# Four buffers for quantised weight pieces, the query-key product row by row, and the last output tile by column halves

### What does this kernel compute?

```python
def _L0_attn_ref(x, Wq, bq, Wk, bk, Wv, bv):     # x: 16384 x 1024
    q = x @ Wq.T + bq;  k = x @ Wk.T + bk;  v = x @ Wv.T + bv
    return softmax(q @ k.T / sqrt(1024)) @ v

def bitlinear(x, W, b):                          # W1: 4096 x 1024, W2: 1024 x 4096
    w_scale = clip(mean(abs(W)), EPS)
    Wq = clip(round(W / w_scale), -1, 1) * w_scale
    x_scale = clip(max(abs(x), axis=-1), EPS)
    xq = round(x * (127 / x_scale)) * (x_scale / 127)
    return xq @ Wq.T + b

x = x + layernorm(_L0_attn_ref(layernorm(x), Wq, bq, Wk, bk, Wv, bv))
x = x + layernorm(bitlinear(gelu(bitlinear(layernorm(x), W1, b1)), W2, b2))
```

### What does the change do?

The change has four parts. The fp8 pieces of the weights go through four buffers instead of two. The second column half of M is computed row by row, each row's eight products together, in the order 4 to 7, 0 to 3, with the evictions and squares of rows and the first two tiles of key transposes placed between. In the first feed-forward tile, the second tile's norm, absolute maximum and rounding come one step earlier. The last output tile is computed by column halves, evicted, normalised, added (on VectorE in place of GpSimd) and stored by halves.

```diff
-        w8 = [at(f"w8{i}", [P, E], F8, R_V + (32 + i) * KIB) for i in range(2)]
+        w8 = [at(f"w8{i}", [P, E], F8, R_V + (32 + i) * KIB) for i in range(4)]
...
                 def weight_fp8(w):                                  # ScalarE
                     a.wait_ge(d_cl, w + 1)
-                    if w >= 2:
-                        a.wait_ge(w8_st[w % 2], 16 * (w // 2))
-                    a.activation(out=w8[w % 2][:], in_=w16[w % 3][:],
+                    if w >= 4:
+                        a.wait_ge(w8_st[w % 4], 16 * (w // 4))
+                    a.activation(out=w8[w % 4][:], in_=w16[w % 3][:],
...
+M_ORDER = (4, 5, 6, 7, 0, 1, 2, 3)
...
+                pe.wait_ge(g_id, 2)                                 # TensorE
+                for n, e_ in enumerate(M_ORDER):
+                    if e_ % 2 == 0:
+                        pe.wait_ge(m_cpd, e_ // 2 + 1)
+                    else:
+                        pe.wait_ge(m_cpa, e_ // 2 + 1)
+                    for d in range(EC):
+                        if n == 0:
+                            pe.wait_ge(wk_ct, EC + d + 1)
+                        mm = pe.matmul(mb[e_][:],
+                                       wq_b[:, d, e_ * P:(e_ + 1) * P],
+                                       wk_b[:, d, 512:1024], start=(d == 0),
+                                       stop=(d == EC - 1))
+                    mm.then_inc(m_mm, 1)
+                    if n == 6:
+                        pe.wait_ge(m_cpd, 6)
+                        pe.wait_ge(m_cpa, 6)
+                        own_keys(0)
+                        own_keys(1)
+
+                pe.wait_ge(g_bq, 1)
+                pe.wait_ge(m_cpa, 8)
...
-                m_squares(0)                                        # ScalarE
+                m_squares(0, 1)
+                m_squares(0, 3)
+                m_evict(1, 1)
+                m_squares(0, 5)
+                m_squares(0, 7)
+                m_evict(1, 3)
                 normalise(0)
+                m_evict(1, 5)
                 normalise(1)
-                m_evict(1)
                 own_keys(1)
+                m_evict(1, 7)
                 own_keys(3)
                 normalise(2)
-                m_squares(1)
+                m_squares(1, 1)
+                m_squares(1, 3)
                 normalise(3)
+                m_squares(1, 5)
+                m_squares(1, 7)
...
+                    if t == 0:                                      # VectorE
+                        quant_x(1)
                     if t < NT_OWN:
                         h_bias(t, 4)
                         h_bias(t, 5)
                         h_max(t, 1)
-                    if t + 1 < NT_OWN:
+                    if 1 <= t and t + 1 < NT_OWN:
                         quant_x(t + 1)
...
-                        if k == 1 and t + 1 < NT_OWN:               # ScalarE
+                        if k == min(t, 1) and t + 1 < NT_OWN:
                             norm_c(t + 1)
-                        if k == 2 and t + 1 < NT_OWN:
+                        if k == min(t, 1) + 1 and t + 1 < NT_OWN:
                             round_x(t + 1)
...
+                for k in range(4):                                  # TensorE
+                    ff_down(NT_OWN - 1, k, (0,))
+                    if k < 2:
+                        turn_h(NT_OWN - 1, k + 2)
+                for k in range(4):
+                    ff_down(NT_OWN - 1, k, (1,))
...
+                def last_out():                                     # VectorE
+                    t = NT_OWN - 1
+                    o, y = ob[t % 2], x2[t % 5]
...
+                    for h in range(2):
+                        cs = slice(h * 512, h * 512 + 512)
+                        v.wait_ge(dn_ck, 4 * t + 4 + 4 * h)
+                        v.scalar_tensor_tensor(
+                            out=o[:, cs], in0=dn[:, cs],
+                            scalar=s2[:, t % 4:t % 4 + 1], in1=b2[:, cs],
+                            op0=ALU.mult, op1=ALU.add).then_inc(d_o, 1)
+                        v.wait_ge(d_o, t + 1 + h)
+                        mm = v.bn_stats(out=f_st[:, 2, h, :], in_=o[:, cs])
+                    done(mm)
+                    v.bn_aggr(out=f_mv[:, 2, :], in_=f_st[:, 2, :, :]
+                              ).then_inc(d_f[2], 1)
+                    v.wait_ge(g_x2, NT_OWN)
+                    for h in range(2):
+                        cs = slice(h * 512, h * 512 + 512)
+                        v.wait_ge(a_on, t + 1 + h)
+                        v.tensor_tensor(out=y[:, cs], in0=o[:, cs],
+                                        in1=y[:, cs], op=ALU.add
+                                        ).then_inc(d_y, 1)
```

More of the change, by code:

```diff
@@ L134, in build_program @@
             (R_G, R_G + 2 * KIB, R_V + 38 * KIB))]
-        w8 = [at(f"w8{i}", [P, E], F8, R_V + (32 + i) * KIB) for i in range(2)]
+        w8 = [at(f"w8{i}", [P, E], F8, R_V + (32 + i) * KIB) for i in range(4)]
         zn = [[at(f"zn0{i}", [P, E], F16, R_X + 2 * KIB * i)
-               for i in range(2)],
+               for i in range(4)],
               [at("zn10", [P, E], F16, R_V + 38 * KIB),
@@ L149, in build_program @@
         m_hi = at("m_hi", [P, 4, E], BF16, R_C)
-        sq_d = at("sq_d", [P, 512], BF16, R_G)
-        sq_a = at("sq_a", [P, E], BF16, R_G + 2 * KIB)
+        sq_d = at("sq_d", [P, 4, 512], BF16, R_G)
+        sq_a = at("sq_a", [P, 512], BF16, R_N)
         gst = at("gst", [P, 8, 4, P], F16, R_P)
@@ L281, in build_program @@
         a_sq = sem("a_sq")
+        d_sq = sem("d_sq")
         d_ft = sem("d_ft")
@@ L336, in build_program @@
         a_w8 = sem("a_w8")
-        w8_st = [sem(f"w8_st{i}") for i in range(2)]
+        w8_st = [sem(f"w8_st{i}") for i in range(4)]
         wv_ld = sem("wv_ld")
@@ L364, in build_program @@
         g_y = sem("g_y")
+        d_y = sem("d_y")
         y_st = [sem(f"y_st{i}") for i in range(5)]
@@ L702, in _ @@
                         ff_columns(1, t + 1)
-                    if t >= 2:
+                    if 2 <= t <= NT_OWN:
                         add_y(t - 2)
@@ L838, in _ @@
                         s.wait_ge(a_w8, w + 1)
-                        s.dma_start(out=w_dst(w), in_=w8[w % 2][:]
-                                    ).then_inc(w8_st[w % 2], 16)
+                        s.dma_start(out=w_dst(w), in_=w8[w % 4][:]
+                                    ).then_inc(w8_st[w % 4], 16)
                     if u == 124:
-                        for i in range(2):
-                            s.wait_ge(w8_st[i], 16 * 32)
+                        for i in range(4):
+                            s.wait_ge(w8_st[i], 16 * 16)
                         s.wait_ge(prod_mm, prod(u - 1, 4))
@@ L879, in store_y, with store_last @@
                                 in_=x2[t % 5][:]).then_inc(y_st[t % 5], 16)
+                def store_last():
+                    t = NT_OWN - 1
+                    for h in range(2):
+                        cs = slice(h * 512, h * 512 + 512)
+                        s.wait_ge(d_y, h + 1)
+                        s.dma_start(
+                            out=y_out[own(t) * P:(own(t) + 1) * P, cs],
+                            in_=x2[t % 5][:, cs]).then_inc(y_st[t % 5], 16)
                 store_zn(NU - 2, 0)
@@ L891, in _ @@
                         load_zl(t + 4)
-                    if t >= 2:
+                    if 2 <= t <= NT_OWN:
                         store_y(t - 2)
+                store_last()
                 for i in range(5):
-                    s.wait_ge(y_st[i], 16 * len(range(i, NT_OWN, 5)))
+                    n = len(range(i, NT_OWN, 5))
+                    s.wait_ge(y_st[i], 16 * (n + (i == (NT_OWN - 1) % 5)))
             @block.tensor
             def _(pe):
[L900 to L926, removed]
                 def own_keys(n):
@@ L940, in own_keys @@
                     mm.then_inc(t0_mm, 1)
+                for d in range(EC):
+                    pe.wait_ge(wq_ct, d + 1)
+                    pe.wait_ge(wk_ct, d + 1)
+                    for e_ in range(EC):
+                        mm = pe.matmul(mb[e_][:],
+                                       wq_b[:, d, e_ * P:(e_ + 1) * P],
+                                       wk_b[:, d, 0:512], start=(d == 0),
+                                       stop=(d == EC - 1))
+                        if d == EC - 1:
+                            mm.then_inc(m_mm, 1)
[5 more added lines that the diff above has]
+                        pe.wait_ge(m_cpa, e_ // 2 + 1)
+                    for d in range(EC):
+                        if n == 0:
+                            pe.wait_ge(wk_ct, EC + d + 1)
+                        mm = pe.matmul(mb[e_][:],
+                                       wq_b[:, d, e_ * P:(e_ + 1) * P],
+                                       wk_b[:, d, 512:1024], start=(d == 0),
+                                       stop=(d == EC - 1))
+                    mm.then_inc(m_mm, 1)
```

(131 more changed lines are left out.)

### What does the profiler show before the change?

One profiled execution on the slowest core, in us unless ns is written; L12 is line 12 of the kernel. 1 busy time (PEld: TensorE's weight loads), 2 busy tenths in 40 slices (PEclk: granted clock), 3 DMA queues, 4 the chain that ended last, 5 costly groups with the idle time before them and its releaser, 6 DMA issues.

```text
span 2580.6 us, 48111 instructions; the slowest of 8 cores (2556.4 to 2580.6 us)
## 1 busy us (share of the span) xinstructions
PE 2488.3 (96%) x14276; PEld 1236.4 (48%) x14276; DVE 1734.1 (67%) x2659; ACT 1477.9 (57%) x1930; POOL 708.2 (27%) x1310
## 2 busy tenths in 40 slices
PE   6999999999999999999999999999999799999997
PEld 3445555555555555444444444444444344444443
DVE  4367777777777776766666667767776555555653
ACT  4446666666666665446556645545553455556653
POOL 2733444434434442301111101111111122222221
PEclk8999999999999999999999999999999899999999
DMA  9525555455455554435655545656656310110000
GB/s 285 160 87 179 170 161 187 157 170 180 157 182 167 162 188 150 155 129 175 223 199 211 208 143 194 215 188 198 201 167 173 124 42 34 42 42 30 37 17 25
DMA packets 126763, 381.65 MB, mean 148 GB/s; under 512 B 18096, under 2 KB 30384, under 8 KB 126384
## 3 DMA queue, kind: packets, MB, share of 16 engines
q1 hardware_dynamic: 106384, 308.31, 35.8%
q0 software_dynamic: 20128, 70.27, 9.0%
HBM read 265.29 MB, written 115.34 MB: 147 GB/s over the span
## 4 chain that ended last, share of the span: by engine, by line
PE 89%; DMA 4%; ACT 3%; issue 2%; SPq 1%; DVE 1%; ACTq 0%; POOLq 0%; DVEq 0%; POOL 0%
PE Z L1063 31%; PE X L981 28%; PE dn L1150 9%; PE up L1132 8%; PE tb L991 8%; DMA w_scr<-w 3%; PE gb L953 2%; PE pj L1108 2%; ACT pb L1756 1%; DMA wk_f<-wk_in 1%; PE mb L911 1%; SPq L863 1%; DMA zn_scr<-zn 0%; ACT pt L1685 0%; PE ts L937 0%
## 5 line engine op out<-in xcount | busy, mean ns | idle before, releaser
L1063 PE MATMUL Z<-vb,pt 128*128 128x512 f16 x4096 | 924.6, 379 | 0.0
L981 PE MATMUL X<-kb,qa 128*128 128x512 f16 x3584 | 844.1, 381 | 2.8 <-DVE cb L1346 1.3
L1063 PEld LDWEIGHTS Z<-vb,pt 128*128 128x128 f16 x4096 | 396.2, 98 | 457.5 <-issue 1.9
L981 PEld LDWEIGHTS X<-kb,qa 128*128 128x128 f16 x3584 | 340.6, 98 | 372.9 <-issue 17.3
L1756 ACT ACTIVATE pb<-cb,nbm,sc 128x1024 f16<-128x1024 f32 x256 | 316.4, 1236 | 277.8 <-DVE nbm L1375 238.6
L1310 DVE SCALAR_TENSOR_TENSOR z_acc<-z_acc,alpha,Z 128x512 f32<-128x512 f32 x480 | 358.1, 746 | 121.2 <-PE Z L1063 112.5
L1685 ACT COPY pt<-tb 128x1024 f16<-128x1024 f16 x256 | 258.9, 1011 | 232.5 <-PE tb L991 232.5
L1132 PE MATMUL up<-w,xqt 128*128 128x512 fp8e4 x1024 | 235.7, 384 | 1.6 <-ACT xqt L1712 1.6
L1150 PE MATMUL dn<-w,hqt 128*128 128x512 fp8e4 x1024 | 225.9, 379 | 0.0
L991 PE MATMUL tb<-ident,pb 128*128 128x128 f16 x2048 | 158.2, 221 | 34.0 <-ACT pb L1756 29.4
L1351 DVE TENSOR_TENSOR cb<-wb,X 128x512 f32<-128x512 f32 x128 | 88.1, 688 | 151.7 <-PE X L981 151.7
(11 more groups left out here) (155 smaller groups left out, 2760.0 us busy)
## 6 DMA issues: line engine op xcount, KB each, us to landing
xst<-x_in SPq DMA_DIRECT2D x64, 1024.0 KB, 6.4
k_scr<-kb SPq DMA_DIRECT2D x64, 896.0 KB, 8.8
kb<-k_scr SPq DMA_DIRECT2D x64, 896.0 KB, 7.8
xn_scr<-vb SPq DMA_DIRECT2D x64, 512.0 KB, 7.2
vb<-xn_scr SPq DMA_DIRECT2D x32, 1024.0 KB, 8.0
wst<-w1t POOLq DMA_DIRECT2D x64, 512.0 KB, 6.4
wst<-w2t POOLq DMA_DIRECT2D x64, 512.0 KB, 5.8
w_scr<-w SPq DMA_DIRECT2D x64, 128.0 KB, 4.4
```

The costliest lines, as they stand in the source:

```text
L981: mm = pe.matmul(bank[:], q[:, a + c, :], k[:, :, c, :], start=(first and c == 0), stop=(last and c == 3), skip_group_check=not first)
L1063: mm = pe.matmul(Z[n % 3][:], pt[i][:, kt, :], vb[:, vslot(bb, kt), cs], start=(kt == 0), stop=(kt == EC - 1))
```

### How long did it take before?

| | |
|---|---|
| time, median of 3 runs | 2578.79 us |
| the profiled execution's own time | 2582.22 us |
| its span (core 0, the slowest) | 2580.6 us |
| spans of the eight cores | 2580.6, 2574.5, 2566.7, 2559.2, 2567.2, 2556.6, 2573.1, 2556.4 us |
| mean granted clock of cores 0 to 7 | 0.987, 0.989, 0.991, 0.991, 0.992, 0.993, 0.988, 0.993 |
| TensorE busy | 2488.3 us (96%) |
| VectorE busy | 1734.1 us (67%) |
| ScalarE busy | 1477.9 us (57%) |
| GpSimd busy | 708.2 us (27%) |

### What happened to the run time?

Faster: a run takes 0.94% less time than it did.

The changed kernel takes 2554.22 us in the median of four runs, beside 2577.76 us for the kernel before on the same chip. The ratio is 0.9906, with a 95% interval from 0.9886 to 0.9925: some 24 us, or 0.9%, faster.

What follows compares the result with a forecast made beforehand. TensorE was taken to bound the kernel nearly everywhere. Fp8 buffers (28 us on core 0, 16 on core 6), feed-forward tile (4), end (2) and start (zero) gave some 29 us less overall: 2550 us, between 2538 and 2564.

Steps and rivals of the forecast that it cites:

- that term: Weight pieces: four fp8 buffers end ScalarE's store waits and TensorE's waits for exponentials; about 28 us on core 0, 16 on core 6.
- The sum: Weight pieces, 1640 to 2000 us: core 0 lost 24.1 us idle and some 5 to the clock; core 6 14.1 and some 3.
- The first feed-forward tile: Earlier norm and rounding remove a 2.2 us wait and most of the slowed clock behind it: about 4 us.
- The last tile: At the end, half-size VectorE addition and early half eviction gain, transposes wait a little more: about 2 us net.
- The start: First row's wait for the last cast and the later sum of squares eat what interleaved transposes give: counted zero.
- The total: Whole kernel: falls by some 29 us to 2550 us; core 0 from 2580.6 to about 2547 us.
- the level of core 6: Core 6 goes from 2573.1 to about 2551 us and may end last.
- The road to no gain: Rounding, copies and loads delay exponentials just as long, start 3 us longer: about 2582 us; chance 0.04 for within 0.2%.

### Why was the prediction right, term by term, and where its terms were off?

**The cause.** The change made the kernel 24 us faster (2577.76 to 2554.22 us), and the number of buffers between ScalarE's fp8 copy of a weight piece and its store to HBM is why. Putting four buffers into the kernel before, and nothing else, took 2554.92 us (ratio 0.9907, interval 0.9888 to 0.9927) beside 2580.45 us for the kernel before in the same runs; three took 2554.71 us; the changed kernel with two buffers took 2576.76 us, which can't be told from the kernel before (ratio 0.9978, interval 0.9953 to 1.0003).

**How a wait off the busiest engine came to cost.** The forecast said that ScalarE's waits for stored pieces, 85.3 us in 13 waits on core 0, held back the exponentials, and that TensorE lost 25.2 us to those. That is what happened. A unit with three pieces and two buffers had to wait inside itself for its own first store; a unit with two pieces did so once on core 0, for 0.64 us. The exponentials stand behind the copies in ScalarE's order, and TensorE needs them for its next transposes. Some 4 us of each wait was slack. Core 3 waited 69.3 us in 12 waits and lost 15.6 us against the 439.5 us that the stretch takes without the waits, which leaves 4.5 us in each wait that cost nothing; core 0 waited 85.3 us in 13 waits and lost 35.9 us, which leaves 3.8 us. Between these two cores nothing more was hidden: core 0 waited 16.0 us longer than core 3 and lost 20.3 us more. That the copies stand ahead of the exponentials is read from the timeline; no run moved them behind.

**The size of that term.** The forecast was 28 us on core 0 and 16 us on core 6. Measured from the first rounding to the last product with the values, core 0 fell from 475.4 to 440.7 us, by 34.7 us, and core 6 from 459.7 to 439.4 us, by 20.3 us. Both were undersized by about a fifth, and the slowed clock is the larger part of that. These are core 0's windows for the stretch, before and after:

```profile
1535.40:2010.80 475.40, 444.43 (x2380) 211.69 (x2379) 345.13 (x509) 244.86 (x344) 78.56 (x184) 0.98 0.62 191
...
1535.30:1976.00 440.70, 436.28 (x2380) 211.07 (x2379) 344.29 (x509) 247.56 (x344) 78.85 (x184) 0.99 0.66 210
```

TensorE's idle time fell by 26.6 us, from 31.0 to 4.4, and its busy time for the same 2,380 products by 8.2 us, which is the clock. The sum had 24.1 us of idle time and some 5 us of clock. On core 6 the fall was 13.4 us of idle time and 6.9 us of clock, where the sum had 14.1 and some 3. The window that the sum used, 1640 to 2000 us, missed 6.8 us of core 0's idle time (4.8 us ahead of it and 2.0 us behind), but 4.4 us of the stretch's idle time stay after the change. Once the waits were gone the eight cores, which had needed 455 to 475 us, all needed 439 to 441 us.

**The first feed-forward tile, 4 us forecast.** This is the step that missed. The forecast counted TensorE's wait of 2.2 us for the second tile's rounding as gone and put nothing for the wait behind it. The 2.2 us are gone, but TensorE's next wait, for ScalarE's copy of the transposed tile (xqt), grew from 1.4 to 1.5 us to 2.9 us on every core. The two together fell by only 0.7 to 0.8 us. Core 1 before the change:

```profile
2036.23 0.61 PE L991 MATMUL tb<-ident,xq 128*128 128x128 f16 x8 [2.17 <-ACT xq L1792]
2038.37 0.61 PE L991 MATMUL tb<-ident,zl 128*128 128x128 f16 x8 [1.53 <-ACT xqt L1712]
```

From the last product with the values to the first ff_down, core 0 went from 57.0 to 49.1 us and core 1 from 55.1 to 56.1 us; the mean fell by 1.7 us, and by 0.8 us in the profile with the old start put back. Core 0's large gain is mostly another wait and the clock behind it. Core 1 after the change, in the timeline of TensorE:

```profile
1993.02 0.61 PE L1017 MATMUL tb<-ident,xq 128*128 128x128 f16 x8 [4.51 <-ACT xq L1883]
1995.25 16.85 PE L1158 MATMUL up<-w,xqt 128*128 128x512 fp8e4 x64 [1.62 <-ACT xqt L1793]
2011.94 0.61 PE L1017 MATMUL tb<-ident,xq 128*128 128x128 f16 x8
2015.47 0.61 PE L1017 MATMUL tb<-ident,zl 128*128 128x128 f16 x8 [2.92 <-ACT xqt L1793]
```

Before its first ff_up this core still waits 4.51 us for the first tile's rounding (3.35 us before), which the change does not touch, and its 64 products then take 16.85 us. Core 0 waited 4.37 us there before and not at all after, and its 64 products went from 16.57 to 14.28 us. What sets that first wait on a core is not shown.

**The last tile, 2 us forecast.** The tail behind the last product fell from 12.3 us to about 9.0 us on every core. More than half of that was paid ahead of it. With the last tile's products cut by column halves, only 8 products cover a transpose and its copy where 16 did, and the layer norm of the tile before stands in ScalarE's order: TensorE's waits for the transposed h rose from 3.7 to 5.0 us, and the ff_down stretch from 500.5 to 502.0 us on five cores. On cores 1, 5 and 7 it was 503.5 or 503.6 us: there the granted clock was 0.97 from 2450 to 2500 us, where it was 1.00 on core 0. A wait of 2.3 us for the transposed h lies in front of it, but the other cores have that too; why the clock fell on these three is not shown. The net is 1.4 us in the mean of the cores, near the forecast and too small to show in the time.

**The start, forecast as zero.** It was zero as far as can be measured. From the first product of M's second half to the first query row took 33.8 us before and 34.1 us after on core 0. The interleaved transposes hide the evictions (TensorE's wait for the last of them fell from 3.2 to 0.8 us), but the sum of squares, now behind a normalisation on ScalarE, makes TensorE wait 4.3 us where it waited 2.4 us. With the old start put back into the changed kernel the time was 2555.68 us, and the mean span over its runs 2544.9 us beside 2544.2 us with the new one. The first product with the values came 1.9 us later after the change in the mean of the cores (152.0 us where it was 150.1); with the old start put back it came at 151.1 us.

**The total.** 2550 us was forecast and 2554.22 us measured; the fall was some 24 us of the 29 us forecast. The forecast took the fall from one profiled execution and set it off against the median. The profiled executions did fall by 29.2 us (2582.22 to 2553.01 us), but the one before stood 3.4 us above its median of 2578.79 us. That the level of core 6 came out (2551 us forecast, 2549.5 us measured) is in part luck: the weight pieces gave 20.3 us where 16 were forecast, and the first product with the values came 4.6 us later where nothing was forecast. Core 0, the slowest in the profile before, fell from 2580.6 to 2536.3 us, and core 1 ended last, at 2551.4 us. The weight stretch no longer tells the cores apart; what does is when each gets its first weights (first product with the values at 147 to 157 us) and how it passes into the feed-forward layer (49 to 56 us).

**The road to no gain.** The forecast's strongest rival, that rounding, copies and loads would hold the exponentials back just as long without the buffer wait, did not occur: TensorE is busy for 284.77 of 285 us from 1640 us on core 0 after the change, so neither VectorE's share nor ScalarE's three copies of 1.15 us reach the path.

The Trainium skill, on its page "Perfetto Trace Analysis", under "Optimization Strategy", reads the same gap repeated on the engine that should be saturated as a sign that there may be too few buffers for the next tile. By that reading the fix was the number of fp8 buffers, and the trace agrees: TensorE waited 12 times for the exponentials in core 0's weight stretch before, and not once with three or four buffers.

### What carries over to other kernels?

When a producer works in bursts, count the pieces of its largest burst against its buffers: with one buffer too few the last piece of a burst waits for a whole store (up to 8.8 us here), and with as many buffers as the burst has pieces the wait was gone entirely here, since no copy then found its buffer's last store still under way. Then look at what stands behind that wait in the same engine's order: the copies themselves held up nothing, the exponentials queued behind them did. Reordering work around short waits moved them more than it removed them: three such rearrangements together gave some 2.6 us in the mean span and nothing that shows in the time of the slowest core.

### What did the runs show of the hardware that was not expected?

- The cost of the delayed stores differs much by core at equal work: before the change the 12 or 13 waits summed to between 69.3 and 85.3 us, and the stretch took between 455.1 and 475.4 us. Without the waits, all cores agree within 1.3 us.
- The cores of one execution reach their first product with the values up to 9.8 us apart, after the change in pairs: 148.3 and 156.7, 146.9 and 156.7, 148.1 and 154.1, 155.3 and 150.0 us for cores 0 and 1, 2 and 3, 4 and 5, 6 and 7. The Trainium skill, on its page "Trainium Architecture — The Big Picture", under "The hierarchy (trn2)", says that two cores share one HBM stack, NC0 with NC1 and so on. That one core of each pair comes late fits this, but no run here tests it.
- The two VectorE additions of 128x512 took 0.69 us each, and GpSimd's one of 128x1024 took 2.34 us.
